# The output projection of a retention layer: one fp32 product replaced by three products of high and low halves

### Which function is being tuned?

```python
Q, K, V = split_heads(x @ Wq), split_heads(x @ Wk), split_heads(x @ Wv)
G = jax.nn.swish(x @ Wg + bg)
scores = jnp.einsum('bhtd,bhsd->bhts', Q, K) / scale
ret = jnp.einsum('bhts,bhsd->bhtd', scores * Dmask[None], V)
ret = ret.transpose(0, 2, 1, 3).reshape(B, T, D)
mu = jnp.mean(ret, axis=-1, keepdims=True)
var = jnp.mean(jnp.square(ret - mu), axis=-1, keepdims=True)
ln = (ret - mu) / jnp.sqrt(var + LN_EPS) * ln_gamma + ln_beta
return ln * G @ Wo + bo          # x = x + this
```

### What was edited?

`wo` is split into a high and a low half at the start, as the four other weights are. ScalarE's copy of the transposed gated rows now writes their high half, VectorE subtracts it from the PSUM bank into a low half in slot 12, and the projection in slot 13 waits for that and calls `products`, with three products in the place of each fp32 one.

```diff
-        wq, wk, wv, wg = split
+        split.append([sb(f"wo_{part}", [P, DT, DM], F32R) for part in ("hi", "lo")])
+        wq, wk, wv, wg, wo_parts = split
...
-        YT = sb("YT", [P, DT, SEQ])
+        YT = [sb(f"YT_{part}", [P, DT, SEQ], F32R) for part in ("hi", "lo")]
...
+                if k == 12:
+                    dve.wait_ge(s_ya, b + 1)
+                    dve.tensor_tensor(YT[1][:, :, :].rearrange("p a b -> p (a b)"), BB[:, :],
+                                      YT[0][:, :, :].rearrange("p a b -> p (a b)"), ALU.subtract).then_inc(s_yl, 1)
...
-                    for n in range(4):
+                    for n in range(5):
                         dve.wait_ge(s_whi, n + 1)
-                        dve.tensor_tensor(split[n][1][:, :, :], raws[n][:, :, :], split[n][0][:, :, :], ALU.subtract)\
+                        dve.tensor_tensor(split[n][1][:, :, :], (raws + [wo])[n][:, :, :], split[n][0][:, :, :], ALU.subtract)\
                            .then_inc(s_wlo, 1)
...
-                    act.activation(YT[:, :, :].rearrange("p a b -> p (a b)"), BB[:, :], ACT.Copy).then_inc(s_ya, 1)
+                    act.activation(YT[0][:, :, :].rearrange("p a b -> p (a b)"), BB[:, :], ACT.Copy).then_inc(s_ya, 1)
...
-            for raw, (hi, _) in zip(raws, split):
+            for raw, (hi, _) in zip(raws + [wo], split):
...
-            pe.wait_ge(s_wlo, 4)
+            pe.wait_ge(s_wlo, 5)
...
                 if k == 13:
-                    pe.wait_ge(s_ya, b + 1)
+                    pe.wait_ge(s_yl, b + 1)
                     for t in range(TT):
                         for kk in range(DT):
-                            last = pe.matmul(BB[:, t * DM:(t + 1) * DM], YT[:, kk, t * P:(t + 1) * P], wo[:, kk, :],
-                                             start=(kk == 0), stop=(kk == DT - 1))
+                            last = products(pe, BB[:, t * DM:(t + 1) * DM], [c[:, kk, t * P:(t + 1) * P] for c in YT],
+                                            [c[:, kk, :] for c in wo_parts], start=(kk == 0), stop=(kk == DT - 1))
                     last.then_inc(s_out, 1)
```

More of the change, by code:

```diff
@@ L242, in retention_layer @@
         s_yt = sem("y_transposed")
-        s_ya = sem("yT")
+        s_ya = sem("yT_hi")
+        s_yl = sem("yT_lo")
         s_out = sem("outproj")
```

### Where does the old version spend its time?

The page is one execution under the profiler, slowest core; times in us unless marked ns, Lnnn a source line. Parts: engine busy times, 40 slices in busy tenths (PEclk is TensorE's granted clock), DMA queues, the critical chain, the costliest instruction groups (busy, mean ns, idle before and its releaser), DMA issues. The chain is left out here.

```text
span 1863.1 us, 37506 instructions
## 1 busy us (share of the span) xinstructions
PE 1587.9 (85%) x13687; PEld 1331.0 (71%) x13712; DVE 1244.7 (67%) x3308; ACT 935.3 (50%) x2255; POOL 608.3 (33%) x812
## 2 busy tenths in 40 slices
PE   4999758998759999937999999967888659999996
PEld 3777545664359999936777788755665449999996
DVE  3888646776479899845555555444766478888885
ACT  1222124555347777724555555542655326666663
POOL 1233222221113232215556666531221112434342
PEclk9988768999879999969999999985999769999998
DMA  4000046551356877840000000006552235756664
GB/s 140 1 1 0 1 93 136 120 119 36 118 173 200 240 203 214 246 113 1 1 1 2 1 2 1 1 19 149 138 129 66 74 130 182 211 177 210 197 191 104
DMA packets 123578, 193.07 MB, mean 104 GB/s; under 512 B 14616, under 2 KB 97240, under 8 KB 120280
## 3 DMA queue, kind: packets, MB, share of 16 engines
q1 hardware_dynamic: 108816, 170.89, 31.1%
q0 software_dynamic: 14592, 19.93, 6.0%
HBM read 154.94 MB, written 37.75 MB: 103 GB/s over the span
## 5 line engine op out<-in xcount | busy, mean ns | idle before, releaser
L970 PE MATMUL e_U<-e_XT_lo,e_WU_hi 128*128 128x256 f32 (+1 forms) x1032 | 298.0, 289 | 2.9 <-DVE e_XT_lo L1199 2.9
L971 PE MATMUL e_U<-e_XT_hi,e_WU_hi 128*128 128x256 f32 (+1 forms) x1032 | 291.8, 283 | 0.0
L972 PE MATMUL e_U<-e_XT_hi,e_WU_lo 128*128 128x256 f32 (+1 forms) x1032 | 291.7, 283 | 0.0
L857 POOL DMA_INDIRECT e_y<-e_YS,e_to_u x76 | 121.4, 1597 | 377.5 <-DVE e_YS L1209 185.3
L970 PEld LDWEIGHTS e_U<-e_XT_lo,e_WU_hi 128*128 128x128 f32 (+1 forms) x1032 | 192.2, 186 | 6.7 <-DVE e_XT_lo L1199 3.7
L971 PEld LDWEIGHTS e_U<-e_XT_hi,e_WU_hi 128*128 128x128 f32 (+1 forms) x1032 | 192.1, 186 | 0.0
L972 PEld LDWEIGHTS e_U<-e_XT_hi,e_WU_lo 128*128 128x128 f32 (+1 forms) x1032 | 192.0, 186 | 0.0
L1191 DVE TENSOR_TENSOR e_WU_lo<-e_WU,e_WU_hi 128x512 fp32r<-128x512 f32 (+1 forms) x258 | 172.3, 668 | 14.2
L2248 ACT ACTIVATE a_PR<-a_S,a_negmax 128x128 f32<-128x128 f32 (+1 forms) x256 | 105.9, 425 | 138.4 <-DVE a_negmax L2180 134.0
L1682 ACT ACTIVATE x_PT<-x_T 128x1024 f32<-128x1024 f32 x128 | 130.8, 1022 | 76.6 <-PE x_T L1811 49.1
L1023 ACT ACTIVATE e_WU_hi<-e_WU 128x512 fp32r<-128x512 f32 (+1 forms) x258 | 155.5, 603 | 0.0
(11 more groups left out here) (373 smaller groups left out, 4493.6 us busy)
## 6 DMA issues: line engine op xcount, KB each, us to landing
e_WU<-in_L_ffn_w SPq DMA_DIRECT2D x30, 1024.0 KB, 7.9
e_WU<-in_L_ffn_up_proj SPq DMA_DIRECT2D x23, 704.0 KB, 4.3
e_WU<-in_L_ffn_gate_proj SPq DMA_DIRECT2D x23, 704.0 KB, 5.8
e_WD<-in_L_ffn_w SPq DMA_DIRECT2D x15, 1024.0 KB, 13.0
e_WD<-in_L_ffn_down_proj SPq DMA_DIRECT2D x23, 640.0 KB, 7.6
x_k_rows<-x_K SPq DMA_DIRECT2D x16, 512.0 KB, 2.9
x_Ks<-x_k_rows SPq DMA_DIRECT2D x32, 256.0 KB, 4.3
x_q_rows<-x_Q SPq DMA_DIRECT2D x16, 512.0 KB, 3.1
```

Source lines behind the costliest of these rows:

```text
L857: pool.indirect_dma_start(out=y_rows, out_offset=where, in_=YS[n][:, t, :], in_offset=None, compute_op=ALU.add).then_inc(s_ys[n], 16)
L970: pe.matmul(o, hi, XT_lo[n][:, kk, :], start=(kk == 0), stop=False)
L971: pe.matmul(o, hi, XT_hi[n][:, kk, :], start=False, stop=False)
L972: last = pe.matmul(o, lo, XT_hi[n][:, kk, :], start=False, stop=(kk == DT - 1))
```

### How fast was the old version?

| | before |
|---|---|
| median of 3 runs | 1859.56 us (1859.48 to 1863.23) |
| profiled execution | 1864.88 us, span 1863.1 us |
| busy over the span: PE / PEld / DVE / ACT / POOL | 1587.9 / 1331.0 / 1244.7 / 935.3 / 608.3 us |
| 110 to 140 us: PE / DVE / ACT / POOL busy | 28.36 / 23.87 / 7.50 / 9.12 of 30 us |
| 110 to 140 us: granted TensorE clock | 0.87 of full speed |

### What was predicted before the run?

TensorE and VectorE were taken to limit the retention layer in turns. Overlapped steps' gain, 2.1 us, plus 0.2 for the last sequence, less 0.7 at the start, gave some 1.6 us: 1858.0 us, range 1854.5 to 1862.0.

### Faster or slower?

The edit hardly moved the run time (-0.43%).

The changed kernel takes 1849.29 us (median of 13 runs, 1841.32 to 1856.46); the kernel before took 1859.04 us in the 13 runs beside it. The medians lie 9.75 us apart. The ratio estimated from all these runs is 0.9957 with a 95% interval of 0.9941 to 0.9973: 0.43% faster, some 8 us (0.0043 x 1859). The profiled execution took 1849.68 us.

What follows compares the result with a forecast made beforehand.

Steps and rivals of the forecast that it cites:

- TensorE gains 0.5 us a sequence: Retention layer's output projection: eight fp32 passes holding TensorE 1.93 us become twelve, estimated 1.4 us; about 0.5 us gained per sequence.
- VectorE's subtraction fits into the gap at the step's end: Step's end: the added 0.68 us subtraction fits VectorE's 1.07 us wait for the last scores, leaving 0.39 us slack.
- a step gains 0.3 us: Seven overlapped steps: 0.39 us of slack, 0.1 us allowed for new wait; 0.3 us gained each, about 2 us.
- the fifth weight costs 0.7 us at the start: Start, where TensorE waits for the weight halves: a fifth subtraction adds 0.7 us.
- the last sequence gains 0.2: Last sequence, alone at half the passes' speed: shorter projection gains 0.9 us, exposed subtraction costs 0.7; net 0.2 us.
- the sum of these is the result, 1.6 us: Whole kernel: 2.1 plus 0.2 less 0.7, some 1.6 us, 0.1% of the time; stages behind untouched.
- it might end slower because VectorE's gap is found in one step only: Step ends: without that gap elsewhere, 9 times 0.68 us is paid, 1865 us; slower by over 0.2%, chance 0.08.

### Why was the prediction wrong?

The forecast was 1858.0 us, within 0.2% of before; the kernel became 0.43% faster, 1849.3 us.

**The main cause.** Most of the gain is TensorE's clock, which was at half speed for less of the time: in five full steps of the layer it accounts for 4.26 of 6.11 us, the shorter path for 1.85. The layer is a loop of steps, one per sequence. At the end of each TensorE waits for VectorE's last masked scores, 1.63 us in the kernel before, and there its clock went to half (1.2 of 2.4 GHz) behind each of six such waits. The new projection is 0.38 us shorter, each step with it, and the waits were then followed by the lowered clock at three step ends instead of six and never for the longer 6.8 us. That the clock cost this time is shown by the old kernel with that wait filled by eight idle products (16 passes): with the old projection its steps fell from 23.0 and 24.8 us to 22.8, the clock stayed at 1.00 through them, and it took 0.9951 of the time before. The change and the filler together gave 0.9951 too.

**The step that failed.** The prediction added up TensorE's gain, the subtraction and the fifth weight to 1.6 us and put the change of TensorE's clock at nothing, without a reason. In the traces that term is 4.3 of the 6.1 us that five full steps gained, and, going by that step's length over all the traces, most of the 1.6 us of the one behind them.

**The sum.** The layer ends 8.46 us sooner in the traces (238.53 to 230.07).
- Five full steps give 6.11 us. At full clock a step is 22.78 us with the old projection and 22.41 with the new: 0.37 x 5, 1.85 us, is the shorter path; 4.26 us is clock.
- The start, up to the first sequence's addition, gives 0.45 us. TensorE's first transpose is 0.70 us later (19.67 instead of 18.97). The passes that follow at 45 us stand 0.12 us apart from their first on, where in the kernel before they stood 0.21 apart until 46.3; that gives back 0.8 and is not known to be the change's doing. The first sequence's shorter projection gives the rest, 0.35.
- The step without a front part gives 1.56 us. Over all the traces its length goes by the lowered clock within it: 18.5 and 18.7 us with 3.4 us lowered, 19.8 and 20.3 with 6.8, 20.7 and 20.8 with 10.2 (the change among them), 22.3 with 13.7 (the kernel before).
- The last sequence gives 0.34 us.

**The prediction's terms, one by one.**
- That TensorE gains 0.5 us a sequence, since twelve passes take 1.4 us: they took 1.55, so 0.38.
- That VectorE's subtraction fits into the gap at the step's end: right. The subtraction with the old projection took 1.0013 of the time before, and at full clock steps with and without it are 22.4 us. VectorE had 0.2 us to spare, so it did not cap the gain.
- That a step gains 0.3 us: right in mechanism, and at full clock it is 0.37.
- That the fifth weight costs 0.7 us at the start, and that the last sequence gains 0.2: right in kind. The fifth subtraction lengthened its row by 0.60 us, and the last sequence gained 0.34. The first transpose itself moves from run to run: with the fifth weight it came at 18.89 us in one kernel and at 20.11 in another.
- That the sum of these is the result, 1.6 us: this failed, by a missing term and not by a wrong one. Each term was priced at the clock of the row that it was read from, full for the steps and half for the last sequence, as if the change could not alter it, though the page of before gave 0.87 for 110 to 140 us. The question not asked was what the clock costs the steps now, and whether moving the end of a step moves that.
- That it might end slower because VectorE's gap is found in one step only: it didn't. In the kernel before VectorE waits 1.07 or 1.08 us for the last scores at every one of the six step ends.

**How firm this is.** With the projection made to hold TensorE at least as long as before (17 short passes, 2.14 us against 1.93) the time was 1.0001 of before: the gain needs the shorter projection. That run also had TensorE's wait back at 1.63 us, where the change has 1.45; but with the three products and no subtraction the wait was 1.63 us as well and the kernel still took only 0.9966 of the time before. Each kernel's steps were seen in one trace, so the counts of lowered step ends are of single executions. The mean granted clock of all executions goes with them in the main: 0.921 in 23 runs of the kernel before and 0.920 with the subtraction alone, 0.923 with the products alone, 0.924 with 17 passes, 0.927 with the change, 0.930 with the wait filled, 0.932 with both.

Why a given wait lowers the clock and another of the same 1.63 us doesn't stays open: with the products alone four of six step ends lowered it. One regularity stands in the traces. In the kernel before, with the subtraction alone and with 17 passes, the lowered stretches at the step ends begin 23.9 us apart each time, and in the kernel before a short and a long step together take twice that (23.02 and 24.79). The changed kernel's three don't keep that distance. Perhaps the old steps fall in with a beat that is not their own and the shorter ones out of it; no run tests this.

That the layer's 8.46 us in two traces comes so near to the 8 us of the ratio is in part luck: in these traces the layers behind the first also ended 6.8 us sooner, with none of their instructions changed, and with the subtraction alone the layer ended 1.25 us sooner than before while the median was 2.25 us longer.

### What carries over to other kernels?

Where a loop on TensorE ends each turn in a short wait for another engine, look at the granted clock after the wait before summing passes: turns of the same instructions and different length are the sign. A change of a few tenths of a microsecond in such a loop can be worth several times its passes (here five steps gained 6.1 us where the shorter path alone is worth 1.85), and filling the wait with idle passes is a cheap test of how much the clock holds back. Work that fits into another engine's wait can be priced at nothing, if that is then checked: here 0.68 us of subtraction a step left the full-clock step at 22.4 us.

### What did the runs show of the hardware?

- A wait of 1.63 us on TensorE, with the engine busy before and after it, was followed by a clock at half (1.2 of 2.4 GHz) at six of six step ends of the kernel before, and at four of six with the three products and no subtraction. The Trainium skill tells in "TensorE: Matmul & The Clock Gate", section "A second HAM failure mode: psum-queue depth-cycling", of a kernel whose short idle times between groups of matmuls make the clock swing between its two levels. The trace here agrees, with 0.83 to 0.93 as the mean clock over stretches of 20 us where the filled wait gave 1.00.
- What a lowered stretch costs goes by what it falls on. 3.4 us at half speed cost a step 0.24 us (23.02 against 22.78), 6.8 us cost 2.0 (24.79 against 22.78), and the steps of two other kernels show the same two prices. In the first 9 us of a step VectorE never waits more than 0.2 us at a time; then it waits for TensorE's first projection, 0.84 us at full clock, 0.99 behind a short stretch and 2.63 behind a long one.
- The runs of one kernel go with its mean clock: of the 13 runs of the changed kernel the four fastest (1841.32 to 1846.89 us) had 0.927 to 0.933, the four slowest (1853.70 to 1856.46) 0.922 to 0.925. The Trainium skill says in "TensorE: Matmul & The Clock Gate", section "What's actually happening", that the gate's watch does not start afresh with the kernel, so that the moment of its change varies by run. Single traces here agree: in the first sequence's second projection, at 26 us, passes stood 0.21 us apart in the kernel before and 0.12 with the products alone.
- Eight fp32 passes over 256 columns held TensorE 1.93 us, twelve fp32r passes 1.55: 0.24 and 0.13 us for each. Three fp32r products were cheaper than one fp32 product of two passes (0.39 against 0.48 us).
